# Graph convolution and slice attention on one core: gathered rows split into two fp32r parts in the first pass, bias by an outer product, and the scaled x added one pass later

### What is the reference?

```python
h  = layernorm(x)                                   # per row
def gcn_conv(h, W, b):                              # self loops are in src, dst
    m = (h @ W)[src] * (dinv[src] * dinv[dst])[:, None]
    return segment_sum(m, dst) + b
x1 = gcn_conv(h, W1, b1)
x1 = x1 / max(norm(x1), 1e-12)
x2 = gcn_conv(x1, W2, b2)
x  = x + (x2 + h)                                   # = x2 + scale * x + shift, per row
# then slice attention over all rows: logits, softmax, token sums, attention over tokens, output
```

### Which lines change?

`transform` also makes `root = 1/dinv`, transposes it, splits it and b1 into high and low fp32r parts, and writes three rows of root to DRAM. In `first_conv`, for near graphs, the gathered rows are split (`got_hi` on ScalarE, the rest on VectorE); the one-hots are fp32r in a ring of 8 instead of 16; `agg` begins with an outer product of root and b1 over three rows, then six fp32r matmuls in place of three fp32 ones; `cent` is `agg + own` with no factor, `own_part` no longer runs, and the limit on the length is 1e-12 times root. x is no longer loaded there: `base = product * twice + b2`. In `second_conv` x is loaded, scaled by ScalarE eight tiles ahead and added to base by GpSimd six tiles ahead. The semaphores of `first_conv` are now cleared and given back for near graphs too.

```diff
 # transform, before its main loops
+            dve.reciprocal(m.root[:, :], m.dinv[:, :]).then_inc(root_ok, 1)
+            dve.tensor_scalar(m.tiny[:, :], m.root[:, :], 1e-12, None, ALU.mult).then_inc(root_ok, 1)
+            dve.tensor_copy(b1_hi[:, :], m.b1[0:1, :]).then_inc(root_split, 1)
...
+                done = pe.transpose(turned_root(k, 1, rows_k)[:, 0, :], m.root[:, k * P:k * P + rows_k], m.ident[:, :])
...
 # first_conv
-        new_semaphore = lasting_semaphores(nc, m.lasting) if near else cleared_semaphores(nc, ctx)
+        new_semaphore = cleared_semaphores(nc, ctx)
-            hot = sb("hot", [P, EDGE_RING, WINDOW, P])
+            root_now = sb("root_now", [3, RING, GROUP])
+            got_hi = sb("got_hi", [P, EDGE_RING, D], F32R)
+            hot = sb("hot", [P, HOT_RING, WINDOW, P], F32R)
...
-            def load_x(it, b):
-                ring_wait(sp, z2_stored, it, b, 16, uses_back=1)
-                sp.dma_start(base[:, b, :, :], edge_group(x_rows, RING * it + b)).then_inc(x_in[b], 16)
+            def load_root(g, b):
+                wait(sp, agg_ok, SLOTS * (g - RING + 1))
+                sp.dma_start(root_now[:, b, :], m.root_rows[:, bass.ds(g * GROUP, GROUP)]).then_inc(root_in[b], 16)
...
+            def got_rest(it, b, j):
+                e, k = number(it, b, j), b * SLOTS + j
+                dve.wait_ge(got_hi_ok, e + 1)
+                dve.tensor_tensor(got[:, k, :].bitcast(F32R), got[:, k, :], got_hi[:, k, :].bitcast(F32), ALU.subtract
+                                  ).then_inc(got_lo_ok, 1)
...
-                    dve.scalar_tensor_tensor(cent[:, c, j, :], agg[:, j, :] if near else sums[:, b, j, :],
-                                             m.dinv[:, bass.ds(t, 1)], own[:, b, j, :],
-                                             ALU.mult, ALU.add).then_inc(cent_ok, 1)
+                    dve.tensor_tensor(cent[:, c, j, :], agg[:, j, :] if near else sums[:, b, j, :],
+                                      own[:, b, j, :], ALU.add).then_inc(cent_ok, 1)
...
                     dve.scalar_tensor_tensor(base[:, b, j, :], product[:, place(b, h), j % 2, :], twice[:, b, j:j + 1],
-                                             base[:, b, j, :], ALU.mult, ALU.add).then_inc(z2_ok, 1)
+                                             m.b2[:, :], ALU.mult, ALU.add).then_inc(z2_ok, 1)
...
+                rests(edges, 0)
                 if far is not None:
                     first_result(*far, 0)
...
-                if beyond is not None:
+                if not near and beyond is not None:
                     own_part(*beyond)
+                rests(edges, 1)
                 if far is not None:
                     first_result(*far, 1)
...
-            def add_b2(it, b, j):
-                pool.wait_ge(scaled_ok, number(it, b, j) + 1)
-                pool.tensor_tensor(base[:, b, j, :], base[:, b, j, :], m.b2[:, :], ALU.add).then_inc(base_ok, 1)
...
-                    scale_x(*later, 0)
+                highs(it, b, 18)
...
-                    scale_x(*later, 1)
+                highs(it, b, 20)
...
+                pe.wait_ge(got_lo_ok, min(t + AHEAD + 1, m.nt) if isinstance(t, int) else t + AHEAD + 1)
...
+                pe.matmul(agg[:, j, :], root_now[:, b, j * P:(j + 1) * P].bitcast(F32R), m.b1_rows[:, :].bitcast(F32R),
+                          start=True, stop=False)
                 for n in range(WINDOW):
...
-                    done = pe.matmul(agg[:, j, :], hot[:, b * SLOTS + j, n, :],
-                                     got[:, bass.ds(k, 1), :].rearrange("p a d -> p (a d)"),
-                                     start=n == 0, stop=n == WINDOW - 1)
+                    pe.matmul(agg[:, j, :], hot[:, b % 2 * SLOTS + j, n, :],
+                              got_hi[:, bass.ds(k, 1), :].rearrange("p a d -> p (a d)"), start=False, stop=False)
+                    done = pe.matmul(agg[:, j, :], hot[:, b % 2 * SLOTS + j, n, :],
+                                     got[:, bass.ds(k, 1), :].bitcast(F32R).rearrange("p a d -> p (a d)"),
+                                     start=False, stop=n == WINDOW - 1)
 # second_conv
+                sp.dma_start(x[:, b, :, :], edge_group(m.x, g)).then_inc(rows_in[b], 16)
...
+            def scale_x(it, b, j):
...
+                act.activation(x[:, b, j, :], x[:, b, j, :], ACT.Identity, bias=m.shift[:, bass.ds(t, 1)],
+                               scale=m.scale[:, bass.ds(t, 1)]).then_inc(scaled_ok, 1)
...
+                coming = tile_after(m, it, b, j, 8)
+                if coming is not None:
+                    scale_x(*coming)
...
+            def add_x(it, b, j):
+                pool.wait_ge(scaled_ok, number(it, b, j) + 1)
+                pool.tensor_tensor(base[:, b, j, :], base[:, b, j, :], x[:, b, j, :], ALU.add).then_inc(base_ok, 1)
...
                     normalise(*tile_before(it, b, j, 1))
...
+                sooner = tile_after(m, it, b, j, 6)
+                if sooner is not None:
+                    add_x(*sooner)
...
-                    ring_wait(dve, rows_in, it, b, per_rows)
+                dve.wait_ge(base_ok, t + 1)
```

More of the change, by code:

```diff
@@ L585, in transform @@
         w_in, w_split = sem("w_in"), sem("w_split")
+        root_hi, root_lo = sb("root_hi", [P, m.chunks, P], F32R), sb("root_lo", [P, m.chunks, P], F32R)
+        b1_hi, b1_lo = sb("b1_hi", [1, D], F32R), sb("b1_lo", [1, D], F32R)
+        root_ok, root_turned, root_split, root_out = (
+            sem(n) for n in ("root_ok", "root_turned", "root_split", "root_out"))
         rows_in = [sem(f"rows_in{b}_") for b in range(RING)]
@@ L596, in transform @@
         place = lambda b, h: (2 * b + h) % 4
+        whole = m.nt // P
+        parts = [(0, whole, P)] * (whole > 0) + [(whole, 1, m.nt - whole * P)] * (m.nt > whole * P)
+        turned_root = lambda k, wide, rows_k: product[0:rows_k, 3, :, :].rearrange(
+            "p a (k n) -> p (a k) n", n=P)[:, k:k + wide, :]
         @block.sync
@@ L613, in _ @@
                 load(g, g)
+            sp.wait_ge(root_split, 2 * len(parts) + 2)
+            for r, part in enumerate((root_hi, root_lo, root_hi)):
+                for k, wide, rows_k in parts:
+                    sp.dma_start(m.root_rows[r, k * P * P:(k * P + wide * rows_k) * P].rearrange(
+                        "(k p n) -> p k n", p=rows_k, n=P), part[0:rows_k, k:k + wide, :].bitcast(F32)
+                        ).then_inc(root_out, 16)
+            for r, part in enumerate((b1_hi, b1_hi, b1_lo)):
+                sp.dma_start(m.b1_rows[r:r + 1, :], part[:, :].bitcast(F32)).then_inc(root_out, 16)
             loop(sp, m, group)
+            sp.wait_ge(root_out, 16 * (3 * len(parts) + 3))
             for b in range(RING):
@@ L619, in _ @@
         def _(dve):
+            dve.reciprocal(m.root[:, :], m.dinv[:, :]).then_inc(root_ok, 1)
+            dve.wait_ge(root_ok, 1)
+            dve.tensor_scalar(m.tiny[:, :], m.root[:, :], 1e-12, None, ALU.mult).then_inc(root_ok, 1)
+            dve.tensor_copy(b1_hi[:, :], m.b1[0:1, :]).then_inc(root_split, 1)
+            dve.wait_ge(root_turned, 1)
+            for n, (k, wide, rows_k) in enumerate(parts):
+                dve.tensor_copy(root_hi[0:rows_k, k:k + wide, :], turned_root(k, wide, rows_k)).then_inc(root_split, 1)
+                dve.wait_ge(root_split, 2 * n + 2)
+                dve.tensor_tensor(root_lo[0:rows_k, k:k + wide, :], turned_root(k, wide, rows_k),
+                                  root_hi[0:rows_k, k:k + wide, :].bitcast(F32), ALU.subtract).then_inc(root_split, 1)
+            dve.tensor_tensor(b1_lo[:, :], m.b1[0:1, :], b1_hi[:, :].bitcast(F32), ALU.subtract).then_inc(root_split, 1)
             dve.wait_ge(w_in, 16)
@@ L758, in _ @@
         def _(pe):
+            pe.wait_ge(root_ok, 1)
+            for k in range(m.chunks):
+                rows_k = min(P, m.nt - k * P)
+                done = pe.transpose(turned_root(k, 1, rows_k)[:, 0, :], m.root[:, k * P:k * P + rows_k], m.ident[:, :])
+            done.then_inc(root_turned, 1)
+            pe.wait_ge(root_split, 2 * len(parts) + 2)
             pe.wait_ge(w_split, 2)
@@ L820, in first_conv @@
             src_now = sb("src_now", [P, RING, SLOTS], I32)
-            hot = sb("hot", [P, EDGE_RING, WINDOW, P])
+            root_now = sb("root_now", [3, RING, GROUP])
+            got_hi = sb("got_hi", [P, EDGE_RING, D], F32R)
+            hot = sb("hot", [P, HOT_RING, WINDOW, P], F32R)
             agg = ps("agg", [P, SLOTS, D])
             gathered = [sem(f"gathered{k}_") for k in range(EDGE_RING)]
+            root_in = [sem(f"root_in{b}_") for b in range(RING)]
+            got_hi_ok, got_lo_ok = sem("got_hi_ok"), sem("got_lo_ok")
             src_ok, placed, hot_ok, agg_ok = sem("src_ok"), sem("placed"), sem("hot_ok"), sem("agg_ok")
@@ L828, in first_conv @@
         own_in = [sem(f"own_in{b}_") for b in range(RING)]
-        x_in = [sem(f"x_in{b}_") for b in range(RING)]
```

(101 more changed lines are left out.)

42 lines of the change are left out of this document (22 added, 20 removed).

### What does the profiler show before the change?

The page is one execution under the profiler, slowest core; times in us unless marked ns, Lnnn a source line. Parts: engine busy times, 40 slices in busy tenths (PEclk is TensorE's granted clock), DMA queues, the critical chain, the costliest instruction groups (busy, mean ns, idle before and its releaser), DMA issues. The chain is left out here.

```text
span 3864.1 us, 101817 instructions
## 1 busy us (share of the span) xinstructions
PE 3726.8 (96%) x21746; PEld 3058.2 (79%) x21747; DVE 3283.4 (85%) x9192; ACT 2240.3 (58%) x7655; POOL 2395.1 (62%) x3170
## 2 busy tenths in 40 slices
PE   5999899999999988999999999999999899999999
PEld 4999778888888876666666666666666589999999
DVE  8999889999999978999999999999999645555555
ACT  1777656666666666666666666666666523333333
POOL 2777678888788856666666666666666423333333
PEclk8999999999999998999999999999999989999999
DMA  2888778888888864444444444444444368887886
GB/s 88 263 264 263 234 237 275 273 277 274 271 277 272 276 227 158 161 153 161 155 163 163 162 163 153 161 151 163 162 163 163 120 219 282 282 278 280 280 278 231
DMA packets 436677, 828.58 MB, mean 214 GB/s; under 512 B 32131, under 2 KB 335491, under 8 KB 411396
## 3 DMA queue, kind: packets, MB, share of 16 engines
q1 hardware_dynamic: 398852, 723.88, 55.4%
q0 software_dynamic: 37632, 102.81, 9.3%
HBM read 465.85 MB, written 360.71 MB: 214 GB/s over the span
## 5 line engine op out<-in xcount | busy, mean ns | idle before, releaser
L1688 PE MATMUL tokens_n<-weights_n,y 128*128 128x512 f32 x1564 | 735.3, 593 | 0.0
L1936 POOL TENSOR_TENSOR o_base<-o_x,b_out 128x256 f32<-128x256 f32 x392 | 276.9, 742 | 478.5 <-DVE o_out L1946 448.1
L1104 PE MATMUL agg_n<-got_n,hot_n 128*128 x2352 | 543.4, 381 | 26.5 <-DMA got_n<-messages,src_now_n 22.7
L1466 POOL TENSOR_TENSOR weights_n<-expd_n,inv_total_n 128x512 f32<-128x512 f32 x392 | 456.5, 1164 | 117.2 <-DVE inv_total_n L1561 117.2
L1927 ACT ACTIVATE o_hi<-o_turned 128x512 fp32r<-128x512 f32 x392 | 234.2, 597 | 500.9 <-PE o_turned L1915 500.9
L1104 PEld LDWEIGHTS agg_n<-got_n,hot_n 128*128 128x128 f32 x2352 | 447.6, 191 | 91.8 <-issue 31.0
L1952 DVE TENSOR_TENSOR o_lo<-o_turned,o_hi 128x512 fp32r<-128x512 f32 x392 | 271.3, 692 | 262.1 <-ACT o_hi L1927 262.1
L1652 PE MATMUL agg_n<-got_hi_n,hot_n 128*128 x1176 | 453.8, 415 | 25.5 <-DVE got_n L1543 25.1
L1427 ACT ACTIVATE expd_n<-logits_n,neg_top_n 128x64 f32<-128x64 f32 x1568 | 465.1, 308 | 0.0
L996 POOL DMA_INDIRECT got_n<-messages,src_now_n x392 | 408.2, 1041 | 85.9 <-issue 56.0
L1449 POOL DMA_INDIRECT got_n<-messages,src_now_n x392 | 400.3, 1021 | 85.1 <-issue 61.0
(11 more groups left out here) (198 smaller groups left out, 10174.1 us busy)
## 6 DMA issues: line engine op xcount, KB each, us to landing
slice_weights<-weights_n SPq DMA_DIRECT2D x98, 1024.0 KB, 4.1
o_weights<-slice_weights SPq DMA_DIRECT2D x98, 1024.0 KB, 6.0
t_rows<-in_x SPq DMA_DIRECT2D x98, 512.0 KB, 4.5
messages<-t_out SPq DMA_DIRECT2D x98, 512.0 KB, 3.2
own_n<-messages SPq DMA_DIRECT2D x98, 512.0 KB, 5.7
base_n<-in_x SPq DMA_DIRECT2D x98, 512.0 KB, 4.9
messages<-out_n SPq DMA_DIRECT2D x98, 512.0 KB, 3.4
z<-base_n SPq DMA_DIRECT2D x98, 512.0 KB, 3.6
```

What stands on the lines that cost most here:

```text
L1104: done = pe.matmul(agg[:, j, :], hot[:, b * SLOTS + j, n, :], got[:, bass.ds(k, 1), :].rearrange("p a d -> p (a d)"), start=n == 0, stop=n ...
L1466: pool.tensor_tensor(heads(weights[:, b, j, :]), heads(expd[:, j % 2, :]), per_head(inv_total[:, j % 2, :]), ALU.mult).then_inc(weights_ok, 1)
L1688: done = pe.matmul(tokens[c][:, :], m.y[0:rows, b % 2, j, c * P:(c + 1) * P], weights[0:rows, b, j, :], start=at == 0, stop=at == last_tile)
```

### How fast was the old version?

| | |
|---|---|
| median of 3 runs | 3866.52 us |
| the profiled execution, and its span | 3865.89 us, 3864.1 us |
| busy over the span | PE 96%, DVE 85%, ACT 58%, POOL 62% |
| first pass, 800 to 1000 us: busy of 200 us | PE 198.47, DVE 193.09, ACT 133.85, POOL 159.77; DMA share 0.87 |
| first pass, from one half group's `agg` to the next (1000.15, 1004.91, 1009.66 us) | 4.75 us for two tiles |
| first pass, its first eight one-hot builds, when no add ran on POOL | 3.83 us |
| second pass, from one tile's `agg` to the next (2002.67, 2006.72 us) | 4.05 us for a tile |
| second pass, 2000 to 2400 us: idle of POOL, 98 tiles | 87.1 us for var_n (DVE), 27.6 us for inv_total_n (DVE), 15.3 us issue |
| granted TensorE clock in these stretches | 1.00 |

### What was expected?

The prediction took TensorE as the limit of the first pass, VectorE nearly as full, and TensorE as 99% busy in the second. 3866 - 157 (first pass) + 40 (second pass) + 8 (starts) = 3757 us; predicted 3755, range 3695 to 3820.

### What happened to the run time?

Run time went up by 9.9%.

The changed kernel takes 4250.35 us (median of 4 runs, 4248.80 to 4251.58) against 3866.08 us: a ratio of 1.0993, with a 95% interval of 1.0980 to 1.1006. It is 384 us slower. The forecast was 3755 us, in a range of 3695 to 3820.

The account below looks back on a forecast made before the run.

Parts of the forecast that it names:

- too close to run without waits: First pass: VectorE at 7.5 us for a group against TensorE's 7.7; 20 us taken back, also for gathered rows passing ScalarE and VectorE.
- 3.85 forecast: First pass: a half group falls from 4.75 to about 3.85 us, since each of 392 tiles takes 0.45 us less, 177 us.
- A slower kernel: Whole kernel: slower than before by over 0.2%, chance 0.04.
- The length of `agg`: First pass: seven fp32r products at 0.12 us each take 0.84 us for a tile, against 1.29 us for three fp32 products.
- The attention pass: Second pass: GpSimd's added add takes nearly all its idle time and slows VectorE's operations, 0.1 us for each tile, +40 us.
- Smaller terms: Outside the two passes' main terms: preparing root, clearing semaphores and longer starts cost about 8 us.
- The strongest way to the other side: Second pass: GpSimd and VectorE become the limit, each tile takes 4.5 us, 0.45 more, costing 176 us, ending at about 3893.

### Why was the prediction wrong?

**The main cause of the 384 us.** In the changed kernel VectorE's subtraction of the high parts of the gathered rows stands behind `base`, which waits for ScalarE's `out`, which stands behind ScalarE's copy of the transposes, which TensorE makes after `agg`; and TensorE's next `agg` waits for the subtraction. That closes a ring of 6.7 us for two tiles, where TensorE needed 4.75 us before. The ring also contains two smaller losses. Products started more slowly behind each wait, which is told below. And TensorE, idle for about 1.2 us in each half group, had its granted clock below 1.00 in 9 of 120 half groups, which makes about 17 us over the pass (an estimate). With the subtraction moved ahead of `base`, and nothing else, the kernel took 3893.4 us instead of 4250.35: 357 us of the loss, 93%, come from where two calls stand.

**The step that failed.** The forecast said that VectorE at 7.5 us and TensorE at 7.7 us for a group of four tiles were "too close to run without waits", added that the gathered rows must also pass ScalarE and VectorE, and took back 20 us for both. The measured price of that term is 357 us. It compared loads of engines, and the loads were no trouble: VectorE was busy for 6.9 us a group after the change, 51% of the time that a group then took. What mattered was a new edge, from VectorE to TensorE, in front of the instruction that begins each half group. Before the change `agg` waited for gathers that run ahead and for one-hots built two groups before their use; it now waits for an instruction that stands last in a chain through ScalarE and VectorE. The forecast named the two extra engines but did not follow them through the written order. That can be done from the kernel's group functions and these rows of the trace before the change (timeline from 1002 to 1005 us; the last row is a group of the attention pass with its mean ns):

```profile
1003.47 0.60 ACT L1047 ACTIVATE cent_t_n<-turned_n 128x512 f32<-128x512 f32 x1 [1.66 <-PE turned_n L1115]
1003.96 0.83 ACT L1056 ACTIVATE out_n<-product_n,factor_n 128x256 f32<-128x256 f32 x2
1004.83 0.88 DVE L942 SCALAR_TENSOR_TENSOR base_n<-product_n,twice_n,base_n 128x256 f32<-128x256 f32 x2
...
L1543 DVE TENSOR_TENSOR got_n<-got_n,got_hi_n 128x256 fp32r<-128x256 f32 x97 | 50.2, 518 | 0.0
```

The transposes start at 1002.74. From there it is 0.73 us to the copy, 0.49 to `out`, 0.87 to `base`, 0.88 for `base` and 1.04 for two subtractions; with the 1.68 us that the forecast had for `agg`, the ring takes about 5.7 us, an estimate. That is more than the 4.75 us of the kernel before, let alone the 3.85 forecast. A slower kernel had been given a chance of 0.04, and by another way.

**The length of `agg`: forecast at 0.84 us for a tile, in truth 1.17 to 1.55.** The forecast took 0.12 us, the slot of an fp32r product in the attention pass, for all seven products. Two things were wrong with this term.

- The outer product has three rows, not 128, and has no like in the kernel before. It costs about 0.42 us. With the subtraction moved and the slots fixed when the program is built, leaving it out took the kernel from 3841.4 to 3671.75 us. Why it costs that much stays open. The Trainium skill, "TensorEngine Tiling (Array Packing)", section "Key Properties", says that a change of the tiling mode drains TensorE. The late weight load behind the three-row product, 0.31 us instead of 0.12, would fit that, but no run here shows that the mode was what changed. The Trainium skill, "TensorE: Matmul & The Clock Gate", section "Why this matters for your kernels", gives a single matmul over 32 rows the time of one over 128. Set between products of 128 rows, three rows cost three and a half times as much here, and the measurement decides.
- In the attention pass the six products with slots computed in a register stand behind other products, without a wait, and start 0.12 us apart. In the first pass of the changed kernel they follow a wait, and start 0.22 us apart. With the subtraction moved and the slots still computed, TensorE hardly waits, and `agg` fell from 3.14 to 2.56 us in the mean; it still took about 3.1 us in every half group that began with idle time. Fixing the slots when the program is built, whatever slots the edges have, took 141 us off the changed kernel, and 52 us off the one in which the subtraction had been moved (3893.4 to 3841.4). The slot of 0.12 us held in most half groups in which TensorE had not waited, and in none in which it had.

So even without the ring the split with its outer product gives little: 4.60 us for two tiles with the subtraction moved and the slots fixed, against 4.75 before, where 3.85 had been forecast. With the outer product left out as well it took 3.77 us.

**The attention pass: forecast at +40 us, measured at 0.** Its length from first to last `agg` is 1601 us in both traces, and with the x part alone put into the kernel before, the ratio is 0.9995. The forecast said that the add of x would take nearly all of GpSimd's idle time. It took about three fifths (67% to 86% busy). The add needs only data that is there tiles ahead, so it ran in the time in which GpSimd had waited for the variance: that wait fell from 87.1 to 29.4 us in 400 us. A work item with no late input fills gaps; it does not lengthen the chain. VectorE rose from 93% to 95% only.

**Smaller terms.** Preparing root, clearing semaphores and longer starts were put at 8 us. The first `agg` came 3.9 us later than before, and the parts outside the first pass gave back 7 us. VectorE was put at 7.5 us for a group and measured 6.9. That it would be too close to TensorE to run without waits was not borne out at TensorE's measured length: with the subtraction moved and the slots fixed, TensorE at 9.2 us a group never idled from 800 to 1200 us. Only with the outer product left out too, where TensorE's work falls to about 7.4 us a group, do waits for the subtraction come up (800 to 1200 us):

```profile
PE agg_n L1162 <- DVE got_n L950: 10.8, 39, 0.3
```

That is 10.8 us in 400, or about 20 us over that pass of 738 us (an estimate), so 20 us was a fair price for close loads alone. The strongest way to the other side named the attention pass, and the loss came from the first.

### What carries over to other kernels?

When a change puts a new producer in front of the busiest engine, write down for each engine the order of its instructions in one turn of the loop, and follow the new edge backwards through that order until it comes back to its start; the sum along it is a floor on the period, whatever the busy shares are. A producer whose inputs are ready early belongs ahead of the instructions that wait late. And price a product by one with the same rows, the same kind of address and the same neighbours, not by its type alone.

### What did the runs show of the hardware?

- A three-row product between products of 128 rows costs about 0.42 us at a granted clock of 1.00, against 0.12 us for its neighbours with 256 columns.
- Products whose moving rows are addressed through a register start 0.22 us apart when TensorE comes from a wait (1013.12, 1013.34, 1013.56 us in the changed kernel). Without a wait before them they mostly start 0.12 us apart, in the attention pass and also in the first pass once the subtraction is moved (1007.12, 1007.24, 1007.35 us). With fixed addresses they start 0.12 us apart in both cases. That the sequencer's work on the address sets the 0.22 us is an inference: only the two kinds of address were compared.
- With idle time of about 1.2 us in each half group, TensorE's granted clock fell to its lower level for single stretches; a half group at a granted 0.58 took 8.20 us, the two behind it at 1.00 6.6 us each in the mean.
- With GpSimd's add gone from the first pass, and ScalarE's scaling and the load of x with it, VectorE's one-hot build fell from 831 to 551 ns and `own` from 601 to 478 ns, with their instructions unchanged. `base` and `cent`, which read PSUM, stayed within 5 ns (476 to 480 and 472 to 476 ns). That it was the add alone is not shown by this run. The Trainium skill, "GPSIMD Engine Reference", section "1. Specifications", says that GpSimd shares its SBUF interfaces with VectorE and contends with VectorE's instructions that have two SBUF inputs. The trace agrees: both operations that were slowed have two, the other two do not.
